# Issuing each SwiGLU output product one step after its gated products instead of two, on one Trainium2 core

## The diff under test

The output product of step f-1 is issued right behind the gated products of step f, where it was the output product of step f-2. Output 0 thereby moves from behind gated step 2 to behind gated step 1, and stands ahead of `front_up` there. Behind the loop one output product is left instead of two. The products, their operands, buffers and waits are the same.

```diff
                     ins.then_inc(e_gh, 1)
                     if f == 3 and not last:
                         front_x2tok(b + 1)
-                    if f >= 2:
-                        swiglu_out(f - 2)
-                    if f == 1 and not last:
-                        front_up(b + 1)
-                swiglu_out((HT if last else NOW) - 2)
+                    if f >= 1:
+                        swiglu_out(f - 1)
+                    if not last:
+                        if f == 1:
+                            front_up(b + 1)
                 if not last:
                     front_up_first(b + 1)
                 swiglu_out((HT if last else NOW) - 1)
```

## The computation

```python
# L0: layernorm, affine, tanh bias from the condition
# L1: x + up(relu(down(x))), with weights made from the condition
# L2: rmsnorm, gated GELU of width 1024, int8-like rounding, ternary down product, + x
# L3: attention with 16 heads, then SwiGLU of width 1024
def _swiglu(x, gate_w, hidden_w, out_w, out_b):
    return jax.nn.silu(x @ gate_w.T) * (x @ hidden_w.T) @ out_w.T + out_b
a_alpha = (t @ attn_alpha_w.T)[:, None, :]
x = x + a_alpha * _attention(_ada_rmsnorm(x, t, attn_gamma_w, attn_beta_w), W_q, W_k, W_v, W_o)
f_alpha = (t @ ffn_alpha_w.T)[:, None, :]
return x + f_alpha * _swiglu(_ada_rmsnorm(x, t, ffn_gamma_w, ffn_beta_w), gate_w, hidden_w, out_w, out_b)
```

## Baseline

| what | value |
|---|---|
| median of the timed runs | 682.37 us |
| the profiled execution's own time | 684.41 us |
| span of the profile | 682.4 us |
| mean granted TensorE clock, share of full speed | 0.976 |
| PE (TensorE matmul) busy | 620.1 us, 91% |
| DVE (VectorE) busy | 418.3 us, 61% |
| ACT (ScalarE) busy | 390.9 us, 57% |
| POOL (GpSimd) busy | 92.1 us, 13% |
| PE share of the chain that ended last | 65% |

### Profiler output for the unedited kernel

The page is one execution under the profiler, slowest core; times in us unless marked ns, Lnnn a source line. Parts: engine busy times, 40 slices in busy tenths (PEclk is TensorE's granted clock), DMA queues, the critical chain, the costliest instruction groups (busy, mean ns, idle before and its releaser), DMA issues.

```text
span 682.4 us, 9443 instructions
## 1 busy us (share of the span) xinstructions
PE 620.1 (91%) x3486; PEld 417.3 (61%) x3486; DVE 418.3 (61%) x843; ACT 390.9 (57%) x749; POOL 92.1 (13%) x121
## 2 busy tenths in 40 slices
PE   3755798899999999999989999999999999999896
PEld 1412576744457878744468878644578787544586
DVE  0341697598637475788366665986373857981444
ACT  1322578336775458367884575477854584678610
POOL 1002430122000000640000002710000006300000
PEclk9986699999999999999999999999999999999999
DMA  8998640512000001431000005320000005220000
GB/s 259 372 359 285 220 145 30 106 37 50 1 1 1 1 0 44 105 70 34 2 1 1 0 6 111 87 49 2 2 1 0 1 4 114 60 44 2 0 1 32
DMA packets 34877, 45.06 MB, mean 66 GB/s; under 512 B 4752, under 2 KB 27920, under 8 KB 34704
## 3 DMA queue, kind: packets, MB, share of 16 engines
q1 hardware_dynamic: 30128, 31.32, 16.4%
q0 software_dynamic: 3488, 10.49, 5.4%
q10 hardware_dynamic: 1216, 2.66, 1.5%
HBM read 28.45 MB, written 3.15 MB: 46 GB/s over the span
## 4 chain that ended last, share of the span: by engine, by line
PE 65%; DVE 12%; DMA 9%; ACT 8%; issue 3%; SPq 2%; ACTq 1%
PE psum L1375 29%; PE psum L1642 8%; PE psum L1588 8%; PE psum L1631 8%; DVE mx L1201 6%; DMA arena<-in_hyp_w 3%; DMA early_pieces<-in_hyp_w 2%; PE psum L1534 2%; DMA kst<-split 2%; PE psum L1673 2%; PE psum L1470 1%; PE psum L1479 1%; ACT arena L637 1%; ACT arena L718 1%; ACT act L637 1%
## 5 line engine op out<-in xcount | busy, mean ns | idle before, releaser
L1201 DVE TENSOR_REDUCE mx<-psum 128x1 f32<-128x512 f32 x256 | 159.2, 683 | 28.8 <-PE psum L1588 28.8
L858 ACT ACTIVATE arena<-psum 128x512 f32<-128x512 f32 x256 | 140.6, 602 | 57.2 <-PE psum L1631 55.2
L1375 PE MATMUL psum<-act,ghw_hi 128*128 128x512 f32 (+1 forms) x288 | 88.3, 375 | 4.8 <-DVE act L984 2.5
L1588 PE MATMUL psum<-kst,qst 96*128 96x512 f32 x192 | 79.6, 438 | 2.9 <-DMA kst<-split 1.2
L1631 PE MATMUL psum<-qst,kst 98*128 98x512 f32 x192 | 77.0, 422 | 1.9 <-ACT arena L858 1.5
L1375 PE MATMUL psum<-upw_hi,kst 128*128 128x512 f32 x256 | 72.7, 406 | 0.0
L1642 PE MATMUL psum<-arena,vals 128*17 128x512 f32 x512 | 67.4, 598 | 1.3 <-ACT arena L858 1.0
L460 POOL DMA_DIRECT2D kst<-split x36 | 18.1, 509 | 344.6 <-DMA kst<-split 304.0
L1375 PEld LDWEIGHTS psum<-act,ghw_hi 128*128 128x128 f32 x288 | 51.9, 188 | 16.3 <-DVE act L984 4.7
L1588 PEld LDWEIGHTS psum<-kst,qst 96*128 96x128 f32 x192 | 35.9, 188 | 41.5 <-DVE mx L1201 30.4
L1375 PEld LDWEIGHTS psum<-upw_hi,kst 128*128 128x128 f32 x256 | 47.5, 193 | 9.8
(11 more groups left out here) (211 smaller groups left out, 1103.0 us busy)
## 6 DMA issues: line engine op xcount, KB each, us to landing
early_pieces<-in_hyp_w SPq DMA_DIRECT2D x17, 512.0 KB, 8.5
arena<-in_hyp_w SPq DMA_DIRECT2D x15, 512.0 KB, 8.5
qst<-split SPq DMA_DIRECT2D x72, 64.0 KB, 3.5
kst<-split POOLq DMA_DIRECT2D x36, 128.0 KB, 3.6
arena<-in_x SPq DMA_DIRECT2D x4, 512.0 KB, 4.0
arena<-in_up_w POOLq DMA_DIRECT2D x8, 256.0 KB, 5.3
arena<-in_gh_w POOLq DMA_DIRECT2D x8, 256.0 KB, 3.3
out_x<-arena SPq DMA_DIRECT2D x8, 256.0 KB, 2.1
```

What stands on the lines that cost most here:

```text
L858: s.activation(probs[:, kb % 2, i, :], bank[3 + n % RING], ACT.Exp).then_inc(a_p, 1)
L1201: v.reduce_max(mx[:, g % 2, col:col + 1], bank[u % RING], AX.X).then_inc(d_max, 1)
L1375: ins = pe.matmul(dst, lhs(a, c), rhs(z, c), start=start and n == 0, stop=stop and n == len(terms) - 1, skip_group_check=skip)
L1588: pe.matmul(bank[u % RING], qst[g % 3][0:KROWS, i, P * t:P * t + P], keys_of(g)[0:KROWS, i // 2, :], start=True, stop=True).then_inc(e_max, 1)
```

## Measured

New time over old: 1.0059, so slower.

The changed kernel takes 687.58 us in the median of 20 runs, against 683.78 us for the kernel before in 20 runs taken with it. The ratio is 1.0059, with a 95% interval from 1.0044 to 1.0075. On 683.78 us that is 4.0 us more, between 3.0 and 5.1. Every ratio in this document is made from fast runs alone and is not the quotient of the medians, and it leaves out one run of 710.50 us of the kernel before and one of 3188.23 us of the kernel with both places covered.

What follows compares the result with a forecast made beforehand. TensorE was taken as the limit, issuing almost without a gap. 2.3 us at output 0 of three batches plus 1.35 us in the last batch gave 3.65 us; 682.4 + 3.7 = 686.1 us, range 684.2 to 687.5.

Steps and rivals of the forecast that it cites:

- The middle of the loop gains no wait: Mid-loop output products: inputs take 2.85 us, covered by an output product of 1.43 us and a gated step about as long.
- 0.77 us at output 0, in three batches: Output 0 directly behind gated step 1: TensorE waits 0.77 us for the low part in three batches, 2.3 us together.
- to wake: Restart of TensorE at output 0: 0.15 us added to the 0.62 us until the low part ends, giving 0.77.
- SiLU of step 0 is held by its table load: Batch 0, ScalarE: the table load held SiLU to 211.02, so the low part ends at 213.53, TensorE free at 212.91.
- Nothing behind gives the 0.8 us back, and the later SiLU and root-mean-square have slack: Work behind output 0 in three batches stays 0.8 us late; SiLU and root-mean-square move some 2 us without delaying TensorE.
- strongest way to "not slower": Later TensorE waits for transposed activations or DMA absorb the three 0.77 us: 683.8 us; chance of within 0.5%: 0.44.
- 1.35 us at the end: Last batch, last output product: one output product covers its inputs instead of two, leaving about 1.35 us more exposed.
- 0.15 of the cast's wait: Last batch: the cast's vanished wait for an output product, taken off the 2.85 us that the last step's inputs need.
- The sum: Loss at output 0 plus loss in the last batch: 2.3 + 1.35 = 3.65 us, entered as 3.7 us.
- the base of 682.4 us: Whole kernel before the change: start time of 682.4 us, to which 3.7 us was added for 686.1 us.

## Afterwards

### Why the prediction had the loss right and its absolute time just too low

The main cause of the outcome is four exposed waits of TensorE. Issued one step behind its gated step (the gate and hidden products of the same 128 columns), an output product stands too close to its own inputs in two places: at output 0 of the three batches that also prepare the next one (0.77, 0.75 and 0.77 us), and at the last output product of the last batch (1.35 us, of which 0.06 arises at output 0 there without a wait). They sum to 3.64 us; from the first gated matmul of batch 0 to the last output product, the traces differ by 3.57 us. With both places covered by other TensorE work and outputs 0 to 4 still one step behind, the kernel took 682.18 us against 683.52 for the kernel before, a ratio of 0.9989 (0.9971 to 1.0007), and TensorE's timeline shows no wait ahead of an output product.

**"The middle of the loop gains no wait": right.** Between the end of a gated step and its output product stand another output product and another gated step, some 4.2 us (1.43 + 2.79 in the trace), for inputs that take 2.8. In the trace after, TensorE has no idle ahead of these products.

**"0.77 us at output 0, in three batches": right in size, 0.77, 0.75 and 0.77 us.** The 0.15 us that the prediction added "to wake" came from no row that it named. In the trace after, batch 0, TensorE starts 0.06 us behind the end of the low part, and its first two matmuls take 0.10 us more than two in flow. With `front_up` (1.38 us) put ahead of output 0 to cover it, the stretch from a batch's first gated matmul to the next batch's first up product fell from 24.2 to 23.4 us in all three batches.

**"SiLU of step 0 is held by its table load": only half of it.** The load stood last in ScalarE's queue and lasted 1.28 us, but it was late itself: two Relus of the next batch's front, 1.31 us together, stood ahead of it. With them behind SiLU 0 the load kept its 1.28 us, SiLU 0 started 0.70 us earlier and found TensorE still at work, and the wait was gone. The sum didn't suffer, as it took the end of the low part from the row. The Trainium skill, in "ScalarE: Activation LUTs", section "What ACT_TABLE_LOAD costs", puts a switch of table sets at 1283 ns for the load and about 2.66 us with the drain that it counts. The trace agrees on the load and not on the rest: the second Relu ended at 209.71, SiLU started at 211.02, and the switch thus cost 1.31 us.

**"Nothing behind gives the 0.8 us back, and the later SiLU and root-mean-square have slack": right.** In batch 0 the first Gelu of the next batch started 2.58 us behind the start of `front_up_first` before (229.20 to 231.78) and 4.00 us behind it after (228.28 to 232.28), yet TensorE lost nothing: the 36 matmuls with the up weights that follow the last output product ran 8.56 us in both traces (233.43 to 241.99 and 232.48 to 241.04). All of the time between batch 0's first gated matmul and the last output product, less the stretches with the four waits, is 365.60 us before and 365.53 after. The prediction's strongest way to "not slower", absorption by later waits, did not happen. A wait of TensorE held back what stood behind it: `front_up`, six matmuls of the next batch, started 1.52 us behind the delayed output 0 though its own input was ready earlier (its low part ended at 209.13, output 0 started at 211.90). The Trainium skill states in "PSUM — Partial Sum Buffer", section "Engine vs sequencer instructions", that matmuls start and complete in program order, and the trace agrees.

**"1.35 us at the end": measured 1.35 us, in part by luck.** The prediction's own terms, 2.85 us of inputs less 0.15 of the cast's wait less 1.43 covered, give 1.27 us and not 1.35. The trace shows 1.29 us in front of the last product. The other 0.06 is at output 0 of that batch, which the prediction put at nothing: its low part was done only 0.09 us ahead, and the product ran 1.49 us (649.20 to 650.69) in place of 1.43. With the change made in the last batch alone its stretch from the first gated matmul to the last output product grew by 1.37 us, and the stretches of the other three stayed at 23.4 us.

**The sum: right as a difference, wrong as a time.** 3.7 us were forecast; the traces show 3.57 us, the medians 3.80, and the timed ratio says 4.0 (3.0 to 5.1). The forecast time of 686.1 us, with a range to 687.5, stood on a start value of 682.4 us from three runs. Over 20 runs the kernel before had a median of 683.78 us, with runs from 681.23 to 687.35. That 1.4 us of start value puts the measured 687.58 us 0.08 us outside the range. The step that failed is the first term of the sum, the base of 682.4 us, taken as if it were exact: it measured 683.78, and the range left 1.4 us above the forecast for the base and the change together. The change itself was priced to within the uncertainty of its measurement.

What stays open: the timed ratio allows 3.0 to 5.1 us, and a residue of up to 1.5 us beside the four waits can't be excluded by it alone. The kernel with both places covered narrows this: what the closer order costs there is at most 0.5 us by its ratio. The figure of 3.6 us itself rests on the traces, one execution each. The differences of up to 0.5 us that the traces show away from the four waits were not followed up.

### What to carry to other kernels

Count for each product what stands in the matmul queue between the last matmul that its inputs need and itself, and compare with the chain through the other engines (here 2.8 us). A distance that is ample in the middle of a loop can be short at its first and last turn: at the first, because other work stands ahead of the chain on its engines, and at the last, because there is no further step to hide it. If an order is to be tightened, put products that don't depend on the chain and are there anyway into those two places (here `front_up` and a held-back output product). Tightening gained nothing here even so: with both places covered the ratio was 0.9989, its interval across 1. And where a forecast is an absolute time, the spread of the base belongs into its range, beside that of the change.

### What the runs showed of the hardware that was not expected

The opening of this kernel, up to the first gate or hidden matmul of batch 0, has the same instructions in all six traces. It took 205.87, 204.18, 203.04, 205.91, 204.65 and 205.32 us. That spread of 2.9 us is nearly the size of the effect, and 1.69 us of it hid nearly half of the effect in the two spans. The difference between before and after is there by the first up product of batch 0 (82.10 against 80.46 us). TensorE's granted clock differs there. Busy time of TensorE by stretch, before; columns: stretch, length, busy (matmuls), granted clock, DMA share, GB/s.

```profile
60.00:75.00 15.00, 9.31 (x54) 0.81 0.72 234
75.00:90.00 15.00, 12.46 (x40) 0.66 0.52 168
```

The same after:

```profile
60.00:75.00 15.00, 9.82 (x58) 0.79 0.73 237
75.00:90.00 15.00, 12.12 (x53) 1.00 0.54 175
```

In the stretch from 75 to 90 us the granted clock is full (2.4 GHz) throughout after, while its mean before, 0.66, is that of the lower level (1.2 GHz) for about two thirds of the time, by an estimate from the two levels, and 40 matmuls are done in place of 53. Both follow a stretch in which TensorE was busy 9.31 and 9.82 of 15 us at a reduced mean clock. From 90 us on the clock is full in both. Other traces part later: with `front_up` ahead of output 0, the first up product was at 80.62 us and the first gated matmul at 205.91, and the granted clock was 0.77 from 75 to 90 us and 0.96 from 105 to 150. No run separated the clock's part from that of the waits for DMA and ScalarE in the opening, so how much each gives of the spread is open.

A wait that ends costs a little beyond the wait: the two matmuls after it take 0.34 to 0.35 us where two in flow take 0.24 us (211.90 to 212.24 and 677.31 to 677.66 after, 675.43 to 675.77 before). Even an input that is just in time costs some of this: where the low part was done 0.09 us ahead of the product and the profile shows no wait, the first two matmuls took 0.31 us (649.20 to 649.51 after).
